# Two-pass attention: when a group of heads may start, and how banks and reciprocals are used in the last layer

### Which function is being tuned?

```
# layer 0: 16 heads, causal; a head's q and k are 8 content columns and 32 rope columns
kv_c = x @ W_kv;  kv_c = kv_c * rsqrt(mean(kv_c * kv_c) + EPS) * g_kv
q_c = x @ W_q
k_content, v = heads(kv_c @ W_kdec), heads(kv_c @ W_vdec)
q_content = heads(q_c @ W_qdec)
k_rope, q_rope = rope(heads(x @ W_krope)), rope(heads(q_c @ W_qrope))
attn = softmax(causal(q @ k.T * scale));  out = (attn @ v) @ W_o
# layer 3: 16 heads of 64 columns, not causal
q, k, v = z @ wq @ fcq_w + fcq_b, z @ wk @ fck_w + fck_b, z @ wv @ fcv_w + fcv_b
out = softmax(q @ k.T / sqrt(64)) @ v @ fco_w + fco_b
```

### What does the change do?

It has three parts, all in the plan and in the steps; no arithmetic is added or left out.

1. At a border between groups `plan` goes on as soon as the group that starts has its own inputs in the order (`begun`): its `stack` in attentions 0 and 1, its `keys` in attention 3. What is left of the preparation runs on beside the new group. In attention 0 `prepare` now waits in so many words for what it needs of the batch's rows (`query`, `content`).
2. In attention 3 queries and keys take a bank one after the other; each bank is given back by a step of its own for the low part ("low queries", "low keys"). The plain scores wait for the high parts alone; the wait for the low parts stands ahead of the shifted scores (`shifted_wait`).
3. In attention 3 the reciprocals go from the bank to SBUF (`self.wide`); the second half gives the bank back, and `scaled` is a step after it with both inputs in SBUF.

```diff
@@ Turned.plan
             if n % steps == 0 and i < len(groups):
-                while gens.get(i) in self.running:
+                while not self.begun(groups[i]):
                     self.step()
@@ Turned
+    def begun(self, bg):
+
+        return ("stack", bg) in self.order
@@ Turned.both_pe
             a, left = self.first(v[2]), self.left[v]
             e.wait_ge(*k.made_v[t, "read", ("maxima", v[0:2])])
+            self.shifted_wait(e, v)
@@ Attention0.prepare
             yield from self.row(0, "v")
+        while ("query", b) not in o:
+            yield
         for a in "qk":
...
             o.append(("rope", (b, g, a)))
             yield
+            yield
+        while ("content", (b, "q")) not in o:
             yield
         self.pair.take(("stack", (b, g)))
@@ Attention3
-    shared = {"turned": "scaled", "output": "added", "narrow": "narrow", "bias": "bias", "maxima": "maxima", "queries": "queries",
-              "keys": "keys", "value": "value"}
+    shared = {"turned": "inverse", "output": "added", "narrow": "narrow", "bias": "bias", "maxima": "maxima", "queries": "low queries",
+              "keys": "low keys", "value": "value"}
@@ Attention3.prepare
-        yield "bank"
-        yield "bank"
-        self.use("queries", (b, g))
-        self.use("keys", (b, g))
-        yield
+        for what in ("queries", "keys"):
+            yield "bank"
+            self.use(what, (b, g), "low " + what)
+            yield
+            self.read("low " + what, (b, g))
@@ Attention3
+    def begun(self, bg):
+        return ("keys", bg) in self.order
+
     def scores_wait(self, e, u):
+        e.wait_ge(*self.k.made_a[self.tag, "high queries", u[0:2]])
         e.wait_ge(*self.k.made_a[self.tag, "high keys", u[0:2]])
-        e.wait_ge(*self.k.made_v[self.tag, "read", ("queries", u[0:2])])
-        e.wait_ge(*self.k.made_v[self.tag, "read", ("keys", u[0:2])])
+
+    def shifted_wait(self, e, v):
+        e.wait_ge(*self.k.made_v[self.tag, "read", ("queries", v[0:2])])
+        e.wait_ge(*self.k.made_v[self.tag, "read", ("keys", v[0:2])])
@@ Attention3.ending
-        self.use("turned", bg, "scaled")
+        self.use("turned", bg, "inverse")
         yield
         o.append(("half inverse", bg))
         yield
-        o.append(("inverse", bg))
+        self.read("inverse", bg)
         yield
-        self.read("scaled", bg)
+        o.append(("scaled", bg))
         yield
@@ Attention3
     def half_inverse(self, e, i, half):
-        x = self.Mb["turned", i][:, 256 * half:256 * half + 256]
-        return e.reciprocal(x, x)
+        c = slice(256 * half, 256 * half + 256)
+        return e.reciprocal(self.wide[:, c], self.Mb["turned", i][:, c])
...
     def scale_dve(self, e, i):
-
-        e.wait_ge(*self.k.made_v[self.tag, "inverse", i])
-        return self.Mb["turned", i]
+        e.wait_ge(*self.k.made_v[self.tag, "read", ("turned", i)])
+        return self.wide
```

More of the change, by code:

```diff
@@ L2012, in both_pe @@
                     ins.then_inc(*k.summed.up(key))
+    def shifted_wait(self, e, v):
+        pass
     def fill_pe(self, e, u, X):
@@ L2673, in half_inverse @@
     def half_inverse(self, e, i, half):
-        x = self.Mb["turned", i][:, 256 * half:256 * half + 256]
-        return e.reciprocal(x, x)
+        c = slice(256 * half, 256 * half + 256)
+        return e.reciprocal(self.wide[:, c], self.Mb["turned", i][:, c])
     def inverse_dve(self, e, i):
-        self.half_inverse(e, i, 1).then_inc(*self.k.made_v.up((self.tag, "inverse", i)))
+        k, t = self.k, self.tag
+        e.wait_ge(*k.made_v[t, "half inverse", i])
+        self.half_inverse(e, i, 1).then_inc(*k.made_v.up((t, "read", ("turned", i))))
     def scale_dve(self, e, i):
-        e.wait_ge(*self.k.made_v[self.tag, "inverse", i])
-        return self.Mb["turned", i]
+        e.wait_ge(*self.k.made_v[self.tag, "read", ("turned", i)])
+        return self.wide
     def scaled(self, i):
-        return self.tag, "read", ("turned", i)
+        return self.tag, "scaled", i
     def maxima_dve(self, e, i):
@@ L2764, in prepare_dve @@
             e.wait_ge(*k.summed[t, "turned", i])
+            e.wait_ge(*k.made_v[t, "scaled", self.last(i)])
             self.half_inverse(e, i, 0).then_inc(*k.made_v.up((t, what, i)))
@@ L2768, in prepare_dve @@
             e.tt(self.obias, self.Mb[what, i][:, 0:1], k.wt(3, "fob"), ALU.add).then_inc(*k.made_v.up((t, "read", (what, i))))
-        elif what in ("queries", "keys"):
+        elif what in ("low queries", "low keys"):
+            what = what[4:]
             X, hi, lo = self.Mb[what, i], self.parts[what[0] + "h"], self.parts[what[0] + "l"]
```

### Where does the old version spend its time?

The page is one execution under the profiler, slowest core; times in us unless marked ns, Lnnn a source line. Parts: engine busy times, 40 slices in busy tenths (PEclk is TensorE's granted clock), DMA queues, the critical chain, the costliest instruction groups (busy, mean ns, idle before and its releaser), DMA issues. The chain is left out here.

```text
span 3064.0 us, 39617 instructions
## 1 busy us (share of the span) xinstructions
PE 2734.3 (89%) x15416; PEld 1543.3 (50%) x15416; DVE 1700.6 (56%) x2993; ACT 1223.9 (40%) x2546; POOL 1149.6 (38%) x1045
## 2 busy tenths in 40 slices
PE   6999998899989998978788888999979898998899
PEld 2544454646654444446456656566533333334556
DVE  3444443533337882259587777356466676765623
ACT  1233232333325663133355555366533343432422
POOL 2322220265541100042445443099524443442265
PEclk8999998899997999889799999899989999998999
DMA  2000001011110002046212222211000000001032
GB/s 93 1 1 1 1 1 73 1 56 55 42 53 1 1 1 88 32 101 182 73 54 75 70 58 56 95 42 52 4 1 1 1 1 1 1 1 47 1 132 104
DMA packets 33566, 126.47 MB, mean 41 GB/s; under 512 B 8929, under 2 KB 11746, under 8 KB 27202
## 3 DMA queue, kind: packets, MB, share of 16 engines
q1 hardware_dynamic: 31842, 120.79, 12.1%
q0 software_dynamic: 1536, 3.15, 0.4%
HBM read 106.86 MB, written 17.06 MB: 40 GB/s over the span
## 5 line engine op out<-in xcount | busy, mean ns | idle before, releaser
L307 PE MATMUL ps<-parts 128*128 128x512 f32 (+8 forms) x5544 | 1211.5, 433 | 87.5 <-DVE fw_sb L337 39.7
L307 PEld LDWEIGHTS ps<-parts 128*128 128x128 f32 (+3 forms) x5544 | 673.7, 191 | 610.3 <-issue 291.1
L317 ACT ACTIVATE work<-ps 128x512 f32<-128x512 f32 (+5 forms) x954 | 520.8, 571 | 955.9 <-PE ps L307 862.0
L321 POOL TENSOR_TENSOR work<-work 128x512 f32<-128x512 f32 x380 | 508.3, 1353 | 502.3 <-ACT work L317 298.4
L337 DVE TENSOR_REDUCE fw_sb<-ps 128x2 f32<-128x1024 f32 (+3 forms) x384 | 415.4, 1087 | 274.3 <-PE ps L307 273.3
L307 PE MATMUL ps<-work 128*32 128x256 f32 (+5 forms) x2396 | 365.5, 422 | 8.5 <-DVE work L334 4.9
L307 PE MATMUL ps<-work,fw_sb 128*128 128x512 f32 (+1 forms) x720 | 327.5, 554 | 13.7 <-DVE work L321 8.2
L317 ACT ACTIVATE fw_sb<-ps 128x512 f32<-128x512 f32 (+5 forms) x394 | 204.8, 537 | 308.0 <-PE ps L307 263.9
L321 DVE TENSOR_TENSOR work<-work,ps 128x512 f32<-128x512 f32 (+1 forms) x196 | 121.9, 622 | 283.1 <-POOL work L321 273.0
L311 PE MATMUL ps<-wc_sb,fw_sb 128*128 128x128 f32 x1128 | 209.2, 299 | 36.5 <-DVE work L358 11.7
L307 PEld LDWEIGHTS ps<-work 128*32 128x32 f32 (+2 forms) x2396 | 139.3, 138 | 170.1 <-issue 135.8
(11 more groups left out here) (141 smaller groups left out, 3121.9 us busy)
## 6 DMA issues: line engine op xcount, KB each, us to landing
work<-scr_w SPq DMA_DIRECT2D x29, 1024.0 KB, 4.7
work<-scr_places SPq DMA_DIRECT2D x64, 256.0 KB, 4.0
work<-scr_sk SPq DMA_DIRECT2D x64, 128.0 KB, 2.7
scr_sp<-wr_sb SPq DMA_DIRECT2D x64, 128.0 KB, 2.2
fw_sb<-in_f SPq DMA_DIRECT2D x1, 6528.0 KB, 19.3
fw_sb<-in_f SPq DMA_DIRECT2D x1, 5376.0 KB, 15.1
fw_sb<-in_f SPq DMA_DIRECT2D x1, 4608.0 KB, 18.0
work<-scr_w SPq DMA_DIRECT2D x8, 512.0 KB, 5.7
```

The costliest lines, as they stand in the source:

```text
L307: return self.e.matmul(o, l, r, start=start, stop=stop) if self.e else Unwritten()
L317: return self.e.activation(o, i, f, bias=bias, scale=scale)
L321: return self.e.tensor_tensor(o, a, b, op) if self.e else Unwritten()
```

### How fast was the old version?

| | us |
|---|---|
| median of three runs | 3057.36 (3053.97 to 3064.7) |
| the profiled execution | 3065.82 |
| its span, first to last instruction | 3064.0 |
| PE busy | 2734.3 (89%) |
| DVE busy | 1700.6 (56%) |
| ACT busy | 1223.9 (40%) |
| POOL busy | 1149.6 (38%) |

### What was predicted before the run?

PE was taken to bound attentions 0 and 3, losing time to idling and the lower clock. The terms -21 - 18 - 15.5 - 15 = -69.5 us gave 2988 us on the median's scale, range 2950 to 3042.

### What happened to the run time?

Run time went down by 1.1%.

The change took 3021.9 us (median of four runs, 3017.95 to 3025.7) against 3055.7 for the kernel before in the same comparison: 33.8 us less, ratio 0.9887, 95% interval 0.9863 to 0.9912. The forecast was 2988, so the direction and the range held and the size was double what came. The profiled execution took 3025.63 us, its span is 3023.8.

The account below looks back on a forecast made before the run.

Parts of the forecast that it names:

- What bounds the kernel: Attentions 0 and 3: PE is the bound, with idle time and time at the lower clock to be won.
- Attention 0, idle (-21): Attention 0: without the drain, most of 21.4 us of PE's waits at group borders is covered; -21 us.
- 4 x 0.75 = 3 us: Attention 0: new waits at `query`, `rope` and `stack`, priced by the nearest waits, standing where part of 6.4 us stood.
- The clock (-18 and -15): Attentions 0 and 3: with fewer waits PE's clock rises, winning 18 of 23.6 us and 15 of 21 us lost.
- Attention 3, idle (-15.5): Attention 3: PE's idle time falls from 33.9 to 18.4 us as reciprocals and low parts move apart; -15.5 us.
- The counts of matmuls ... stay as they are: Whole kernel: counts of matmuls and of DVE, ACT and POOL instructions unchanged, no DMA moved.
- The held `scaled`: Attention 3: DVE's `scaled` with two SBUF inputs waits on POOL's adds, costing between 0.68 us and 0.68 plus 2.38.
- 18.4 us of waits: Attention 3: PE's score waits left over, 0.96 us in 15 groups and 0.4 in 10, in place of 33.9.
- case D: Rival: attention 3 gains nothing because held `scaled` and cast leave as much idle time; attention 0 gains 39 us, 3018; chance 0.12.
- C: Rival: the clock stays in both stages and only 36.5 us of idle time goes; 3021 us, chance 0.12.
- B: Rival: DVE is never held in attention 3, so 96 us go in both stages; 2961 us, chance 0.15.
- E: Rival: slower, as DVE, held by POOL's adds, bounds attention 3; 3081 us, chance 0.06.

Follow-up runs that it names:

- e8: The change with attention 3's queries and keys issued together again, and attention 0 preparing next batch's query row and content one group earlier, values one later: 2996.3 us.
- e11: e5 with e8's order of preparation in attention 0, and attention 0's reciprocal of 32x512 split into two halves in steps of their own: 2969.5 us.
- e2: The kernel before with only the change's parts in attention 3, attention 0 left as before: 3041.4 us, ratio 0.9954.
- e1: The kernel before with only the change's part in attention 0, attention 3 left as before: 3025.7 us, ratio 0.9914.
- e5: The change with attention 3's queries and keys issued together again, its reciprocals back in PSUM, and its maxima waiting for their copy's slot: 2999.3 us.
- e7: The change with attention 3's queries and keys issued together again and `scaled` done by POOL instead of DVE: 3005.9 us, ratio 0.9839.

### Why was the prediction right or wrong?

1. **What bounds the kernel: right.** PE bounds both stages, and the idle time ahead of the old transposes went as said, 19.1 to 1.2 us. That ahead of attention 3's scores went further than said: 23.6 to 0.9.
2. **Attention 0, idle (-21): a third of it came.** The stage's idle time fell by 7.4 us. The step that failed is "By the nearest waits ... they are 4 x 0.75 = 3 us": six new ones of 2.0 to 3.0 us stood there, 15.8 us in all. They were priced by the short waits next to `query` and `stack`, and POOL's queue "at nothing", where POOL needs 1.27 + 0.61 + 1.29 us in a row ahead of a stack and DVE 3.34 us in one reciprocal. e8's order removed those behind POOL and the reduce, e11 two of the three behind the reciprocal; the stage became 14 and another 12 us shorter.
3. **The clock (-18 and -15): in attention 0 about two thirds, in attention 3 not shown.** In the stretch of the sum attention 0's clock rose from 0.92 to 0.96, so that 0.04 x 270 = 11 us are lost in place of 23.6: 13 of the 18 us. Over the whole stage it is less sure: 0.91 before and 0.90 in e2, 0.93 with the change and 0.91 in e1. In attention 3 the clock rose from 0.95 to 0.98 in the stretch of the sum, but e1 has 0.98 there in the old order. The clock came back further where hardly any wait is left, in e11: 0.96 over the stage, 0.04 x 414 = 17 us lost to the lower level, against 0.09 x 466 = 42 before.
4. **Attention 3, idle (-15.5): the waits went, by 28.1 us, but the sum lacked a term.** The step that failed is "The counts of matmuls ... stay as they are", taken to mean that PE's time stays. The bank taken singly sets queries and keys apart, and PE's work rose from 474 to 496 us; by the timeline it is 1.05 us for each of 32 groups, 33 us at most, and by the rows of queries and keys 24.9 us in some 25 groups. The earlier trace rows had the price, four matmuls of 64 rows in 1.13 us, but queries and keys had no term in the sum.
5. **The held `scaled`: right in kind, too low in size.** It took 2.13 us, near the upper bound of 0.68 + 2.38. The other operation that was held was the subtraction (1.28 us) and not the cast of 8 columns, which fell from 0.56 to 0.34 us. PE's scores hardly waited for either, so 18.4 us of waits that the sum left standing were not there. That case D's number (3018) lies near the result does not make it right: it wanted idle time ahead of the scores as large as before, and there was hardly any. C's number (3021) lies on the result, and even its idle gain does: 36.5 us forecast in both stages, 7.4 + 28.1 = 35.5 measured. That is luck: one term was 13.6 us too great and the other 12.6 too small, and what kept the time up was PE's longer work, which C does not have. B would have needed `scaled` at 0.68. E did not come: DVE was busy for 439 of 559 us in attention 3, and PE's scores had 0.9 us of waits in the 410 us shown.
6. **The range: held, in part by luck.** The 28.1 us of idle time won in attention 3, more than forecast, and the 22 us of PE's work that the sum lacked largely cancel.

The rule of the Trainium skill that spoke against the change, in "SBUF — State Buffer", section "SBUF: two separate sides", agrees with the rows: `scaled` behind an add's start ends with the add plus its own 0.55 us.

What stays open: 22 to 25 us of the 33 show in PE's work, which is good to 3 us; where the rest is, I did not trace. And why PE's work in attention 0, taken in the same way, fell by 6 to 9 us (424.5 - 0.09 x 466 = 383 before; 377, 374 and 375 with the change, in e1 and in e5) was not looked into.

### What carries over to other kernels?

Before steps are put apart to free a buffer, look whether they run at the same time on different rows of the array: four matmuls in the time of two are seen in a timeline row, not in a count. When a drain is removed, ask of each queue what its longest instruction is and who stands behind it; the new waits here were 2.0 to 3.0 us behind a reciprocal of 3.34 us and a POOL queue of 3.2, not 0.7 to 1.8 like the old ones. And change one thing at a time: in attention 3 one part gave 24 to 27 us and the two others took most of it back.

### What did the runs show of the hardware?

- Four matmuls on 64 rows each, two on rows 0 to 63 and two on rows 64 to 127, hold PE for 1.06 us when issued one behind the other, and two of them alone for 1.05 us.
- A DVE operation with two SBUF inputs that starts just after a POOL add of 128x1024 (2.37 us) ends shortly after the add: 0.55 us after it for 128x512, which takes 2.68 and 2.89 us so, and 0.02 us after it for the subtraction of 128x8, which takes 2.30 us so and 0.17 otherwise. What it waits is the add's remainder, whatever its own size.
- Taking one held operation off DVE moved the conflict to the next: 0.26 to 1.12 us for the subtraction in e7.
- The granted clock of the same instructions in the same order was 0.91 in one execution and 0.93 in another (attention 0 in e1 and in e5).
